# A fused attention and mixture-of-experts layer: the second token tile's router in one piece, its gate transposes behind unit 12, and five gate copies on ScalarE

### What is the reference?

```python
x = x + attn(layernorm(x), Wqkv, Wout, Wpos, coeffs)   # 16 heads of 8, positional bias from FIR-filtered ramps
y = layernorm(x)
# the part that the change touches:
h = y @ Wm + bm
t = h.reshape(tokens * H, HD)          # H = 8 sub-tokens of HD = 16
w = softmax(t @ expert_emb)            # E = 16 experts
topw, topi = top_k(w, 2)
hmid = gelu(einsum('td,edi->tei', t, W1) + b1)   # I = 64
eo = einsum('tei,eio->teo', hmid, W2) + b2
comb = (take_along_axis(eo, topi) * topw).sum(axis=1)
x = x + comb.reshape(tokens, D) @ Wo + bo
```

### What does the change do?

TensorE: g3 moves from behind unit 10 to behind unit 11, ahead of y2; t1 stands alone behind unit 12; y3 moves from behind unit 12 to behind unit 13; y4 moves from behind unit 13 to the head of unit 14's steps. ScalarE copies g1, g2, g3, g4 and g6 instead of g2 and g4. VectorE keeps the copies of g0, g5 and g7, and runs the second tile's router up to gate_products with only weigh(0) in between. On GpSimd two steps of the second tile change places.

```diff
-         10: "g2 g3", 11: "y2", 12: "t1 y3", 13: "g4 g5 y4", 14: "g6 g7", 15: "y5 r0 y6 o0 r1 r2 y7 r3"}
+         10: "g2", 11: "g3 y2", 12: "t1", 13: "g4 g5 y3", 14: "y4 g6 g7", 15: "y5 r0 y6 o0 r1 r2 y7 r3"}
...
-BY_SCALAR = {10: 2, 13: 4}
+BY_SCALAR = {8: 1, 9: 2, 10: 3, 12: 4, 14: 6}
...
             pack_hidden(1)
+            split_probs(1)
             add_bo(1)
-            split_probs(1)
...
             invert_sum(1)
-            copy_gates(1)
-            weigh(0)
             first_choice(1)
             others(1)
             best_other(1)
             second_key(1)
-            copy_gates(3)
-            weigh(1)
+            weigh(0)
             second_choice(1)
             choices(1)
             gate_products(1)
+            copy_gate_columns(1)
+            weigh(1)
             weigh(2)
-            copy_gate_columns(1)
+            copy_gates(5)
             weigh(3)
-            copy_gates(5)
             weigh(4)
-            copy_gates(6)
             copy_gates(7)
             weigh(5)
```

### What did one profiled run look like?

How to read it: one execution, slowest core, us unless ns; L and a number is a source line. 1 busy time by engine, 2 the same in 40 slices (tenths; PEclk the granted TensorE clock), 3 DMA queues, 4 the chain that set the end, 5 groups by cost and what they waited for, 6 DMA issues and landing times. The chain is left out here.

```text
span 94.1 us, 1953 instructions; the slowest of 8 cores (91.4 to 94.1 us)
## 1 busy us (share of the span) xinstructions
PE 81.0 (86%) x711; PEld 51.9 (55%) x711; DVE 62.6 (67%) x177; ACT 59.2 (63%) x90; POOL 37.7 (40%) x56
## 2 busy tenths in 40 slices
PE   5978999599999999999779998999988529999750
PEld 1324474368878777878557966763745112543510
DVE  1561491256899999893984878369799992547341
ACT  2413734986569796973986989698899900636010
POOL 7959144989850089800040170402065130500500
PEclk9999999955599999999999999999999975579999
DMA  1920698997998400000000000000000000000011
GB/s 48 169 94 21 118 236 166 385 260 128 325 349 250 183 0 7 0 3 7 0 0 0 0 7 0 0 0 0 0 0 14 0 0 0 0 0 0 0 32 31
DMA packets 3938, 6.67 MB, mean 71 GB/s; under 512 B 356, under 2 KB 1560, under 8 KB 3928
## 3 DMA queue, kind: packets, MB, share of 16 engines
q1 hardware_dynamic: 3808, 6.32, 25.9%
q10 hardware_dynamic: 120, 0.22, 1.2%
HBM read 6.36 MB, written 0.18 MB: 69 GB/s over the span
## 5 line engine op out<-in xcount | busy, mean ns | idle before, releaser
L540 DVE CUSTOM_DVE_ANT_0 kept<-s_bank,strip 128x512 f32<-128x512 f32 x32 | 21.7, 689 | 9.9 <-PE s_bank L860 9.1
L869 PE MATMUL e_bank<-const_sb,kept 128*128 128x128 f32 x128 | 21.8, 299 | 1.8 <-ACT kept L432 1.8
L432 ACT ACTIVATE kept<-kept,lowest 128x512 f32<-128x512 f32 x32 | 21.8, 722 | 1.9 <-DVE lowest L540 1.9
L481 ACT ACTIVATE hid<-e_bank 128x1024 f32<-128x1024 f32 (+1 forms) x17 | 15.8, 982 | 8.7 <-PE e_bank L1079 8.6
L869 PEld LDWEIGHTS e_bank<-const_sb,kept 128*128 128x128 f32 x128 | 16.3, 153 | 6.0 <-issue 2.4
L860 PE MATMUL s_bank<-k_pack,q_rows 128*128 128x512 f32 x24 | 12.7, 528 | 0.0
L880 PE MATMUL m_bank<-probs_t,v_ext 128*32 128x128 f32 x256 | 9.9, 275 | 0.2 <-ACT probs_t L438 0.2
L1007 PE MATMUL s_bank<-hid,small_sb 128*32 128x512 f32 (+1 forms) x64 | 9.8, 689 | 0.0
L438 ACT COPY probs_t<-e_bank 128x1024 f32<-128x1024 f32 x9 | 9.0, 1002 | 0.6 <-PE e_bank L869 0.6
L1079 PEld LDWEIGHTS e_bank<-h_pack,w_pack 64*128 64x128 f32 x64 | 5.0, 194 | 7.9 <-issue 4.7
L1079 PE MATMUL e_bank<-h_pack,w_pack 64*128 64x256 f32 x64 | 8.1, 339 | 0.9 <-DVE h_pack L733 0.6
(11 more groups left out here) (160 smaller groups left out, 124.8 us busy)
## 6 DMA issues: line engine op xcount, KB each, us to landing
strip<-bias_rows SPq DMA_DIRECT2D x7, 514.0 KB, 10.9
small_sb<-in_small SPq DMA_DIRECT2D x1, 739.5 KB, 17.2
strip<-bias_rows SPq DMA_DIRECT2D x2, 257.0 KB, 3.6
w_raw<-in_w_rows SPq DMA_DIRECT2D x1, 512.0 KB, 15.0
x_all<-in_x_keys SPq DMA_DIRECT2D x2, 128.0 KB, 2.7
fir<-in_fir ACTq DMA_DIRECT2D x1, 192.0 KB, 4.7
const_sb<-in_const SPq DMA_DIRECT2D x1, 138.0 KB, 4.6
wqk_sb<-in_wqk SPq DMA_DIRECT2D x1, 128.0 KB, 4.4
```

Source lines behind the costliest of these rows:

```text
L432: nc.scalar.activation(row, row, ACT.Exp, bias=lowest[:, n, a:a + 1], scale=-1.0).then_inc(exp_done, 1)
L481: nc.scalar.activation(hid[t][:, cp, 2 * ep:2 * ep + 2, parts, :].rearrange("p e a q -> p a e q"), e_bank[n % 2][:].rearrange("p (a e q) - ...
L540: nc.vector.tensor_tensor_reduce(out=kept[:, n % KEPT, a, :], in0=s_bank[r % RINGS][:], in1=strip[:, 2 * p + a, t:t + S], scale=1.0, scala ...
L869: last = nc.tensor.transpose(e_bank[e % 2][:, (a * KT + j) * 128:(a * KT + j + 1) * 128], kept[:, n % KEPT, a, j * 128:(j + 1) * 128], ident)
```

### How long did it take before?

| | |
|---|---|
| median of 3 runs | 95.84 us (95.82 to 96.45) |
| the profiled execution's own time | 95.92 us |
| span of the profiled core (core 3, the slowest) | 94.1 us |
| spans of cores 0 to 7 | 92.3, 92.8, 92.8, 94.1, 91.4, 93.3, 93.9, 91.5 us |
| mean granted TensorE clock of cores 0 to 7 | 0.954, 0.963, 0.957, 0.925, 0.981, 0.954, 0.941, 0.975 |
| TensorE matmuls busy | 81.0 us (86%) |
| VectorE busy | 62.6 us (67%) |
| ScalarE busy | 59.2 us (63%) |
| GpSimd busy | 37.7 us (40%) |

### What did the forecast say?

TensorE's in-order queue, fed by ScalarE's GELUs, sets the pace. Stop 2.9, slow y steps 1.9 and other matmuls 0.8, less 1.6 for copies, give 4.0 us; 3.6 taken off gives 92.2 us, range 91.3 to 93.5.

### What happened to the run time?

Run time went down by 3.4%.

| | before | after |
|---|---|---|
| median | 96.15 us (4 runs, 95.82 to 97.25) | 93.25 us (4 runs, 91.84 to 93.36) |
| the profiled execution's own time | 95.92 us | 93.31 us |
| spans of cores 0 to 7 | 92.3, 92.8, 92.8, 94.1, 91.4, 93.3, 93.9, 91.5 us | 90.2, 91.5, 87.4, 89.3, 87.6, 88.4, 89.0, 90.0 us |
| mean granted clock of the slowest core | 0.925 (core 3) | 0.963 (core 1) |

The ratio of after to before is 0.9658, with a 95% interval of 0.9583 to 0.9732: about 3.3 us less. The ratio leaves disturbed runs out, the medians do not.

What follows compares the result with a forecast made beforehand.

Steps and rivals of the forecast that it cites:

- The stop, from the place of the router behind weigh(1) and beside a join: TensorE's 2.9 us wait at the second half's gate transposes would go, with gate_parts done about 74.2 and TensorE there about 75.0.
- The low clock: After the stop, clock 0.50 for 5.5 us would go: about 1.9 us from y3 and y4, 0.8 from other matmuls.
- The price of ScalarE's copies: Five copies of 0.61 us instead of two, among ScalarE's GELUs, would make units 10 to 13 wait 1.6 us.
- the time of each later step: After unit 13 at 75.6: unit 0.5, gate pair 0.8, y 1.07; unit 14 near 78.0, unit 15 near 80.4.
- The 0.4 us for small waits and for another core becoming the slowest: Allowance for waits left out and a change of slowest core, lowering the forecast gain from 4.0 to 3.6 us.
- From y5 to the last add: The chain from y5 to the end was to stay as it was.
- The way by which the prediction saw no gain at all: Copies delay GELUs that free two PSUM banks; TensorE runs in bursts, clock stays low: 95.9 us; no chance of its own.

### Why was the prediction right, and where it was off?

The main cause: TensorE no longer stands for 2.9 us at the gate transposes of the second tile, and its clock no longer falls after that. The stretch from the first matmul of unit 8 to VectorE's last add went from 21.8 to 23.2 us to 18.2 to 18.3 us on all eight cores. With weigh(1) alone put back ahead of the router's end, TensorE stood for 2.6 us again and the stretch was 22.3 to 22.5 us on seven cores.

How the stop came about shows in the order of time on core 3 of the kernel before:

```profile
73.31 0.68 DVE L654 COPY weighted<-m_bank 128x512 f32<-128x512 f32 x1
73.68 0.50 PE L1079 MATMUL e_bank<-h_pack,w_pack 64*128 64x256 f32 x4
74.10 0.75 DVE L662 SCALAR_TENSOR_TENSOR weighted<-s_bank,small_sb,weighted 128x512 f32<-128x512 f32 x1
...
74.93 1.26 POOL L398 TENSOR_TENSOR weighted<-weighted 128x512 f32<-128x512 f32 x1 [2.92 <-DVE weighted L662]
75.08 1.26 DVE L635 TENSOR_TENSOR top<-key,best 128x128 bf16<-128x128 bf16 x1
...
76.64 0.42 DVE L644 TENSOR_TENSOR gate_parts<-sel,prob_parts 128x256 fp32r<-128x256 bf16 x1
...
77.12 0.69 PE L1019 MATMUL s_bank<-const_sb,gate_parts 128*128 128x128 f32 x2 [2.94 <-DVE gate_parts L644]
```

gate_parts was done 8.40 us behind the start of unit 8 (at 77.06, unit 8 at 68.66), and after the change 5.85. Gone from in front of it are the copies of g1 and g3 (0.64 and 0.68 us), weigh(1) (0.75) and 0.97 of the comparison, 3.0 us in all; 0.4 of it was lost again in two other of the router's operations, which grew longer.

- **The stop, from the place of the router behind weigh(1) and beside a join: right.** The prediction had gate_parts ready 5.5 us behind the start of unit 8 and TensorE at the transposes at 6.3. Measured: 5.85 and 6.15. The input was there by a margin of 0.30 us, not 0.8. The long comparison went from 1.26 to 0.29 us, as no join runs beside it any more. Before, the join began at 74.93 and lasted 1.26 us, and the comparison, begun at 75.08, ended at 76.34, 0.15 us behind it. The Trainium skill, "SBUF — State Buffer", section "Who interferes with whom", says that a VectorE instruction with two inputs in SBUF contends with a GpSimd instruction that reads SBUF, and that the one that starts later is blocked until the other is through; this trace agrees, with that 0.15 us.
- **The low clock, given as about 2.7 us on core 3 (1.9 in two slow y steps, 0.8 in others): right.** The two y steps by themselves come to 1.74 by their rows, twice 1.94 less 1.07. Filling the stop with 24 matmuls of zeros in the kernel before, and moving nothing else, brought the stretch to 20.36 to 20.40 us: 2.8 us less than the 23.18 of core 3, and 1.5 less than on the six cores on which the low clock lasted less long. The Trainium skill, "TensorE: Matmul & The Clock Gate", section "What's actually happening", says that TensorE's clock goes by how busy TensorE has lately been; by that rule nothing but the stop had to be filled, and the trace agrees: y3 took 1.07 us instead of 1.94.
- **The price of ScalarE's copies, given as 1.6 us for units 10 to 13: too high, and so was the time of each later step.** Unit 12 started 5.71 us behind unit 8 instead of 5.02, and unit 13 at 6.67, where the prediction had 6.9. From there to unit 14 and to unit 15 it took 2.10 us each, where the prediction added 2.4: it summed the busy times of a unit, two gate matrices and a y (0.50, 0.8, 1.07), but each group's matmuls start before the shown end of those before them, and from start to start the three took 0.43, 0.67 and 1.00. So y5 came 4.97 us earlier behind unit 8 (16.27 to 11.30), not 4.0; with 2.9 for the stop and 2.8 for the clock, that leaves 0.7 as the price of the copies, not 1.6. From y5 to the last add it is 6.91 us before and 6.92 after, as foretold.
- **The 0.4 us for small waits and for another core becoming the slowest: the step that failed, too small.** The core that was slowest after had started unit 8 at 71.01 us, and that of before at 68.66; these 2.35 us take back half of the 4.96 us. On core 1 the clock had fallen twice ahead of unit 8, about 21 us (granted clock 0.83 from 18 to 22 us, 0.74 from 22 to 26) and about 65 us (0.76 from 64 to 66), in instructions that are the same in both kernels. Without either fall, cores 2, 4 and 5 of the same execution started unit 8 at 66.88, 67.12 and 67.89 us, and their spans were 87.4, 87.6 and 88.4 us, beside 91.5 on core 1. Three of the four executions, at 93.19 to 93.36 us, had one core like core 1, with a span of 91.4 to 91.6 us and a mean granted clock of 0.963, and the other seven had spans of 90.3 or less; the fourth, at 91.84 us, had none, its longest span being 90.0. So most of the miss lies ahead of the changed stretch, whose own gain was 1.0 us more than forecast.

The way by which the prediction saw no gain at all, the copies holding back the GELUs until the clock falls anyway and stays low, did not come about: on core 1 TensorE's waits for GELUs came to 0.7 us, and the granted clock was 1.00 from 72 to 89 us. That the time fell inside the range is in part luck: the stretch gained 1.0 us more than was forecast, the start of unit 8 on the slowest core took back 2.0 us more, and the two misses partly cancel.

What each part is worth, by the stretch (18.27 us with all of them): without the copies on ScalarE 18.75; without TensorE's new order 19.27, as y3 then waits 1.18 us for weigh(1); with weigh(1) ahead of the router's end 20.87 where the clock stayed whole and 22.3 to 22.5 where it fell. Of that last stop, 1.20 us are weigh(1)'s wait for ScalarE's copy of g3, which the kernel before did not have. The copies by themselves, in the kernel before, made it 22.2 to 23.3, longer than before, and the time no shorter (ratio 1.0003, 0.9915 to 1.0092). So VectorE's load by itself was not the limit: with the copies back on it and the new order of VectorE and TensorE kept, 3.1 of the 3.6 us from 21.87 to 18.27 remain. What GpSimd's exchanged steps are worth by themselves is not shown, nor is the router's new order without TensorE's and without the copies.

What stays open is where the clock falls ahead of unit 8. It did so at about 60 to 70 us on 2 of 8 cores after the change, on 3, 2 and 1 in the kernels with the copies back on VectorE, with the copies alone on ScalarE and with weigh(1) put back, and on none in the profiled executions before, with the stop filled and with TensorE's old order, with the same instructions up to there. One profiled execution of each kernel is too little to tie it to anything.

### What carries over to other kernels?

Where one engine works a queue in order and waits once for a long chain on another, look for what stands inside that chain without being needed by it: here two copies of 0.64 and 0.68 us and a weighing of 0.75, and the weighing also started the GpSimd operation beside which the chain's comparison took 1.26 us instead of 0.29. Price a stop of TensorE together with the slow matmuls behind it: the 2.9 us stop here had another 1.5 to 2.8 us behind it. And when cores reach the changed stretch at different times, compare the stretch core by core: eight values within 0.06 us of each other told what the medians, with runs 1.5 us apart, could not.

### What did the runs show of the hardware beyond that?

- The low clock can be kept away without useful work: 24 matmuls of zeros, 2.79 us in all, in the place of the wait gave back 1.5 us on six cores and 2.8 on the slowest (ratio 0.9785, 0.9705 to 0.9866).
- A stop is not always followed by a fall. On core 3 of the kernel with weigh(1) put back, the clock had fallen ahead of unit 8 (0.80 from 60 to 66 us, 0.91 from 66 to 72) and stayed at 1.00 from 76 to 84 us, through the 2.6 us stop and behind it. With the copies of g1, g3 and g6 back on VectorE, the clock of core 0 fell after waits of 0.59 and 0.28 us, where it did not on seven cores with the same instructions.
- After the change two earlier operations of the router overlap two short ones of GpSimd, and take longer: L627 0.54 us instead of 0.29, beside the split of the probabilities (L383, from 73.75 to 74.21 us), and L629 0.36 instead of 0.23, beside add_bo (L372, from 74.17 to 74.67). Each ended 0.15 us or less behind the GpSimd operation. This was not in the sum; its 0.38 us is about as much as the 0.3 us by which gate_parts came later than forecast.

The windows of core 3 with weigh(1) put back, for the second point:

```profile
60.00:66.00 6.00, 5.93 (x35) 2.66 (x35) 4.28 (x18) 4.75 (x6) 0.69 (x2) 0.80 0.00 0
66.00:72.00 6.00, 5.16 (x37) 3.27 (x36) 4.67 (x15) 4.93 (x6) 1.65 (x4) 0.91 0.01 3
76.00:80.00 4.00, 1.52 (x10) 1.03 (x10) 3.32 (x7) 1.24 (x3) 1.26 (x1) 1.00 0.00 0
80.00:84.00 4.00, 4.00 (x33) 1.60 (x36) 2.76 (x4) 3.36 (x5) 1.28 (x1) 1.00 0.00 0
```
